# A transformer with a mixture of experts: the top-4 SwiGLU layer computed per chosen expert on sorted rows instead of per expert on all rows

**Profile.** How to read it: one execution, slowest core, us unless ns; L and a number is a source line. 1 busy time by engine, 2 the same in 40 slices (tenths; PEclk the granted TensorE clock), 3 DMA queues, 4 the chain that set the end, 5 groups by cost and what they waited for, 6 DMA issues and landing times. The chain is left out here.

```text
span 2087.9 us, 32595 instructions
## 1 busy us (share of the span) xinstructions
PE 1718.5 (82%) x12058; PEld 1229.9 (59%) x12058; DVE 1137.2 (54%) x2175; ACT 793.2 (38%) x1847; POOL 405.2 (19%) x404
## 2 busy tenths in 40 slices
PE   1999999998585929995999999996886796499977
PEld 0455555555363616664888888885665474266654
DVE  3655455553664254665666666665675223555552
ACT  1244443344271315663333343333663121254440
POOL 0432223320101012000222223221110101222210
PEclk8999999999795968996999999997997798799985
DMA  3200000000501110000111111112331401200000
GB/s 117 84 9 8 8 8 1 1 1 1 188 2 41 46 55 30 24 9 22 59 42 41 40 40 40 45 36 73 111 106 65 149 26 33 67 16 16 9 10 18
DMA packets 68286, 88.57 MB, mean 42 GB/s; under 512 B 9650, under 2 KB 58620, under 8 KB 68096
## 3 DMA queue, kind: packets, MB, share of 16 engines
q1 hardware_dynamic: 66624, 83.20, 12.7%
q0 software_dynamic: 1536, 3.67, 0.6%
HBM read 80.43 MB, written 10.09 MB: 43 GB/s over the span
## 5 line engine op out<-in xcount | busy, mean ns | idle before, releaser
L1030 DVE TENSOR_REDUCE a_nmax<-ps 112x2 f32<-112x750 f32 x192 | 171.3, 934 | 114.0 <-PE ps L864 71.9
L951 ACT ACTIVATE a_probs<-ps,a_nmax 112x375 f32<-112x375 f32 x384 | 189.2, 590 | 11.8 <-DVE a_nmax L1030 11.8
L881 PEld LDWEIGHTS ps<-ident,a_probs 112*125 112x125 f32 x1152 | 145.6, 190 | 65.9 <-issue 45.4
L1583 PE MATMUL ps<-e_x_high,e_w_high 128*114 128x448 f32 (+1 forms) x432 | 160.6, 372 | 23.9 <-DVE e_down_low L1708 14.1
L881 PE MATMUL ps<-ident,a_probs 112*125 112x112 f32 x1152 | 173.1, 287 | 1.1 <-ACT a_probs L951 1.1
L1584 PE MATMUL ps<-e_x_low,e_w_high 128*114 128x448 f32 (+1 forms) x432 | 159.1, 368 | 0.0
L1585 PE MATMUL ps<-e_x_high,e_w_low 128*114 128x448 f32 (+1 forms) x432 | 159.1, 368 | 0.0
L222 PE MATMUL ps<-ident,xn 112*128 112x112 f32 x144 | 29.2, 397 | 152.5 <-DVE xn L182 141.0
L1642 ACT ACTIVATE e_sig<-ps 114x448 f32<-114x448 f32 (+1 forms) x108 | 58.6, 543 | 216.7 <-PE ps L1585 216.7
L1575 POOL TENSOR_TENSOR e_w_low<-e_w_loaded,e_w_high 128x682 fp32r<-128x682 f32 x34 | 62.4, 1860 | 361.3 <-ACT e_w_high L1624 361.3
L958 ACT ACTIVATE a_probsT<-ps 125x336 f32<-125x336 f32 x192 | 76.3, 448 | 137.9 <-PE ps L881 137.9
(11 more groups left out here) (363 smaller groups left out, 3651.5 us busy)
## 6 DMA issues: line engine op xcount, KB each, us to landing
e_w<-in_L_ffn_W SPq DMA_DIRECT2D x16, 1024.0 KB, 9.9
e_w_loaded<-in_L_ffn_W SPq DMA_DIRECT2D x36, 341.0 KB
e_w<-in_L_ffn_w SPq DMA_DIRECT2D x16, 512.0 KB, 8.0
a_cT<-in_ctxT SPq DMA_DIRECT2D x16, 375.0 KB, 3.0
e_down_loaded<-in_L_ffn_W SPq DMA_DIRECT2D x18, 228.0 KB
sorted_x<-in_zeros SPq DMA_DIRECT2D x2, 1792.0 KB, 12.8
e_x_tile<-sorted_x SPq DMA_DIRECT2D x14, 256.0 KB, 2.8
sorted_y<-e_o_tile SPq DMA_DIRECT2D x28, 128.0 KB, 1.7
```

The costliest lines, as they stand in the source:

```text
L881: last = nc.tensor.transpose(ps[0:KT, TURN[at % 2], t * TQ:(t + 1) * TQ], probs[:, at % 8, t * KT:(t + 1) * KT], ident[0:TQ, 0:TQ])
L951: nc.scalar.activation(probs[:, (4 * i + j) % 8, :], ps[0:TQ, j, 0:CK], ACT.Exp, bias=nmax[:, i % 8, j:j + 1]).then_inc(exped, 1)
L1030: nc.vector.tensor_reduce(nmax[:, i % 8, 2 * pair:2 * pair + 2], ps[0:TQ, 2 * pair:2 * pair + 2, 0:CK], AX.X, ALU.max, negate=True).then_i ...
L1583: nc.tensor.matmul(out, left[0], right[0], start=start, stop=False)
```

**Timings so far.**

| what | value |
| --- | --- |
| median time (3 runs, 2085.89 to 2093.02) | 2088.53 us |
| the profiled execution's own time | 2090.05 us |
| its span in the profile | 2087.9 us |
| mean granted TensorE clock (1 is 2.4 GHz) | 0.907 |
| TensorE busy | 1718.5 us (82%), 12058 matmuls |
| VectorE busy | 1137.2 us (54%) |
| ScalarE busy | 793.2 us (38%) |
| GpSimd busy | 405.2 us (19%) |
| weight load of one half expert into `e_w_loaded` | 36 loads of 341.0 KB |
| HBM read, written | 80.43 MB, 10.09 MB |

**Computes.**

```python
def _L1_ffn_ref(x, Wg, routing_bias, W1, W2, W3, Ws1, Ws2, Ws3):
    E, K = (8, 4)
    D = 256
    H = D * 2 * 4 // 3

    def _swiglu(u, w1, w2, w3):
        h = jnp.einsum('...d,hd->...h', u, w1)
        v = jnp.einsum('...d,hd->...h', u, w2)
        return jnp.einsum('...h,dh->...d', jax.nn.sigmoid(h) * h * v, w3)
    gate = jnp.einsum('bsd,ed->bse', x, Wg) + routing_bias
    _, top_idx = jax.lax.top_k(gate, K)
    mask = jax.nn.one_hot(top_idx, E, dtype=gate.dtype).sum(-2)
    masked_gate = jnp.where(mask > 0, gate, -jnp.inf)
    weights = jax.nn.softmax(masked_gate, axis=-1) * mask
    out = _swiglu(x, Ws1, Ws2, Ws3)
    h1 = jnp.einsum('bsd,ehd->ebsh', x, W1)
    h2 = jnp.einsum('bsd,ehd->ebsh', x, W2)
    eo = jnp.einsum('ebsh,edh->ebsd', jax.nn.sigmoid(h1) * h1 * h2, W3)
    return out + jnp.einsum('ebsd,bse->bsd', eo, weights)
```

**Modification.**

`route` and `experts` give way to one stage, `sorted_swiglu`. It first runs the shared expert on seven tiles of 128 tokens in their own order, while VectorE ranks the experts of each token and works out a place for each of the 4 x 896 = 3584 pairs of token and expert, so that each expert's rows begin at a new tile of 128. GpSimd writes the rows to these places in DRAM by 32 indirect DMAs, and 35 more tiles follow. The number of tiles is fixed; those that no expert fills are computed with the last expert's weights. A tile has the tokens on the partitions, so the moving side is the weights (342 or 340 columns, then 256), and the hidden rows are turned by six transposes and the input rows by two. The three-matmul product stays. Split weights lie in a ring of two, whose side is a register's value; from the second expert on GpSimd makes both the high and the low part, once the last tile of the expert two places earlier has left TensorE, and issues the load of the next expert's weights itself. At the end 32 indirect DMAs gather the four results of each token, and VectorE adds them weighted. Two buffers of 43 x 128 rows are filled with zeros during the first attention.

```diff
--- before.py
+++ after.py
...
+SORTED4 = 43 * P
...
-def experts(nc, core, tag, A, xT, gates, y, E, F, tile, swiglu, cut, before):
...
+def sorted_swiglu(nc, core, tag, A, rows, xT, gates, y, xs, ys, before_it):
+
+    ps, ident = core["ps"], core["ident"]
+    E, K, F = 8, 4, 682
+    F_PAD, NF = 768, 6
+    CHUNKS = ((0, 342), (342, 340))
+    SHARED, NT = 7, 35
+    ALL = SHARED + NT
+    sizes = [P] * 5 + [F - 5 * P]
     with ExitStack() as c:
         sb = lambda n, s, t=FP32: c.enter_context(nc.sbuf_tensor(f"{tag}_{n}", s, t))
         sem = lambda n: core["phases"].sem(f"{tag}_{n}")
...
+        loads = [(up_raw[:], A["w12"][E].rearrange("p (k f) -> p k f", k=KD)), (down_raw[:], A["w3"][E].rearrange("p (f d) -> p f d", f=NF)),
...
+        core["phases"].ask(tag, loads)
+        before_it()
+        up_high, up_low = sb("up_high", [P, 2, KD, 2 * F], FP32R), sb("up_low", [P, 2, KD, 2 * F], FP32R)
+        down_high, down_low = sb("down_high", [P, 2, NF, D], FP32R), sb("down_low", [P, 2, NF, D], FP32R)
+        x_tile = sb("x_tile", [P, 3, 2, D])
+        x_high, x_low = sb("x_high", [P, 2, KD, P], FP32R), sb("x_low", [P, 2, KD, P], FP32R)
...
+        sel = sums[0][:, 4:, :]
...
+        back = [rows, up_raw[0:TQ, :, :].rearrange("p k f -> p (k f)")[:, 0:B * D].rearrange("p (b d) -> p b d", d=D),
+                sb("back2", [TQ, B, D]), sb("back3", [TQ, B, D])]
...
         @block.sync
         def _(sp):
...
+            for n in range(2):
+                sp.wait_ge(up_split, 2 * n + 2)
+                sp.dma_start(up_raw[:], A["w12"][n].rearrange("p (k f) -> p k f", k=KD)).then_inc(up_landed, 16)
+                sp.wait_ge(down_split, n + 1)
+                sp.dma_start(down_raw[:], A["w3"][n].rearrange("p (f d) -> p f d", f=NF)).then_inc(down_landed, 16)
+            sp.wait_ge(scattered, 16 * K * B)
+
+            def load(g):
+                if g >= 3:
+                    sp.wait_ge(xT_ready, 2 * (g - 3) + 2)
+                at = (SHARED + 2 * g) * P
+                sp.dma_start(x_tile[:, g % 3, :, :], xs[at:at + 2 * P, :].rearrange("(t p) d -> p t d", p=P)).then_inc(x_landed[g % 3], 16)
+
+            for g in range(3):
+                load(g)
+            for i in range(ALL):
+                g = (i - SHARED) // 2 + 3
+                if i >= SHARED and (i - SHARED) % 2 == 0 and 2 * g < NT:
+                    load(g)
+                sp.wait_ge(stored[i % 4], 16 * (i // 4 + 1))
+                sp.sem_inc(done, 1)
+                if i == SHARED:
+                    sp.dma_start(y[:], ys[0:N, :].rearrange("(b t) d -> t b d", t=TQ)).then_inc(y_landed, 16)
 
         @block.gpsimd
         def _(pool):
...
+            g_ = nc.gpsimd
...
+            pool.wait_ge(slots_ready, 1)
+            for j in range(K):
+                for b in range(B):
+                    g_.indirect_dma_start(xs[:, :], bass.IndirectOffsetOnAxis(slot_id[:, j, b:b + 1], 0), rows[:, b, :], None)\
+                        .then_inc(scattered, 16)
+            pool.wait_ge(tiles_ready, 1)
+
+            def wait_for_tiles(ready, e, k):
+
+                pool.wait_ge(ready, pool.value_load(until_id[0:1, e:e + 1], min_val=SHARED, max_val=ALL))
+                g_.tensor_tensor(idle[:, k:k + 1], idle[:, 0:1], idle[:, 0:1], ALU.mult).then_inc(waited, 1)
+
+            for n in range(1, E):
+                s = (n + 1) % 2
+                if n == 1:
+                    pool.wait_ge(up_landed, 32)
+                    pool.wait_ge(out_ready, SHARED)
+                else:
+                    pool.wait_ge(sw_landed[0], 16 * (n - 1))
+                    wait_for_tiles(out_ready, n - 2, n - 1)
+                for u in range(2):
+                    part = slice(u * F, u * F + F)
+                    g_.tensor_copy(up_high[:, s, :, part], up_raw[:, :, part]).then_inc(up_halved, 1)
+                    pool.wait_ge(up_halved, 2 * n + 2 + u + 1)
+                    g_.tensor_tensor(up_low[:, s, :, part], up_raw[:, :, part], up_high[:, s, :, part].bitcast(FP32), ALU.subtract).then_inc(up_split, 1)
+                pool.wait_ge(up_split, 2 * n + 4)
+                if n + 1 < E:
+                    g_.dma_start(up_raw[:], A["w12"][n + 1].rearrange("p (k f) -> p k f", k=KD)).then_inc(sw_landed[0], 16)
+                if n == 1:
+                    pool.wait_ge(down_landed, 32)
+                else:
+                    pool.wait_ge(sw_landed[1], 16 * (n - 1))
+                g_.tensor_copy(down_high[:, s, :, :], down_raw[:]).then_inc(down_halved, 1)
+                pool.wait_ge(down_halved, n + 2)
+                g_.tensor_tensor(down_low[:, s, :, :], down_raw[:], down_high[:, s, :, :].bitcast(FP32), ALU.subtract).then_inc(down_split, 1)
+                pool.wait_ge(down_split, n + 2)
+                if n + 1 < E:
+                    g_.dma_start(down_raw[:], A["w3"][n + 1].rearrange("p (f d) -> p f d", f=NF)).then_inc(sw_landed[1], 16)
+            pool.wait_ge(scattered, 16 * K * B)
+            for j in range(K):
+                wait_for_tiles(done, K + j, 8 + j)
+                for b in range(B):
+                    g_.indirect_dma_start(back[j][:, b, :], None, ys[:, :], bass.IndirectOffsetOnAxis(slot_id[:, j, b:b + 1], 0))\
+                        .then_inc(gathered[j] if j < K - 1 else gathered[j + b], 16)
 
         @block.tensor
...
+            def turn(i):
+                t = i - SHARED
+                g = t // 2
+                pe.wait_ge(x_landed[g % 3], 16 * (g // 3 + 1))
+                if t:
+                    pe.wait_ge(x_low_ready, i)
+                else:
+                    pe.wait_ge(slots_ready, 1)
+                    pe.wait_ge(tiles_ready, 1)
+                for k in range(KD):
+                    last = nc.tensor.transpose(ps[:, 7, k * P:(k + 1) * P], x_tile[:, g % 3, t % 2, k * P:(k + 1) * P], ident[:])
+                last.then_inc(xT_ready, 1)
...
+            def widen(i):
+                t = i - SHARED
+                if t >= 0:
+                    need[i] = pe.value_load(need_id[0:1, t:t + 1], min_val=2, max_val=E + 1)
+                    side_of[i] = pe.value_load(side_id[0:1, t:t + 1], min_val=0, max_val=1)
+                    pe.wait_ge(up_split, 2 * need[i])
+                else:
+                    pe.wait_ge(up_split, 2)
+                pe.wait_ge(x_low_ready, i + 1)
+                for ch, (at, size) in enumerate(CHUNKS):
+                    if i:
+                        pe.wait_ge(h_ready, 2 * i - 1 + ch)
+                    for u in range(2):
+                        cols = slice(u * F + at, u * F + at + size)
                         for k in range(KD):
...
+                            if t >= 0:
+                                w = [m[:, bass.ds(side_of[i], 1), k, cols].rearrange("p e f -> p (e f)") for m in (up_high, up_low)]
+                            else:
+                                w = [m[:, 0, k, cols] for m in (up_high, up_low)]
+                            last = product(ps[:, 2 * ch + u, 0:size], (x_high[:, i % 2, k, :], x_low[:, i % 2, k, :]), w, k == 0, k == KD - 1)
                     last.then_inc(up_ready, 1)
...
+
+            def hidden(i):
+                pe.wait_ge(h_ready, 2 * i + 2)
+                if i:
+                    pe.wait_ge(h_low_ready, i)
+                for f in range(NF):
+                    last = nc.tensor.transpose(ps[:, 4 + f // 4, (f % 4) * P:(f % 4 + 1) * P], h[:, i % 2, f * P:(f + 1) * P], ident[:])
+                last.then_inc(hT_ready, 1)
+
+            def narrow(i):
+                if i >= SHARED:
+                    pe.wait_ge(down_split, need[i])
+                else:
+                    pe.wait_ge(down_split, 1)
+                pe.wait_ge(h_low_ready, i + 1)
+                if i:
+                    pe.wait_ge(out_copied, i)
+                for f in range(NF):
+                    m = sizes[f]
+                    left = [t[0:m, i % 2, f * P:(f + 1) * P] for t in (h_high, h_low)]
+                    if i >= SHARED:
+                        right = [t[0:m, bass.ds(side_of[i], 1), f, :].rearrange("p e d -> p (e d)") for t in (down_high, down_low)]
+                    else:
+                        right = [t[0:m, 0, f, :] for t in (down_high, down_low)]
+                    last = product(ps[:, 6, 0:D], left, right, f == 0, f == NF - 1)
+                last.then_inc(out_ready, 1)
+
+            logit()
+            for i in range(ALL + 2):
+                if SHARED <= i + 1 < ALL:
+                    turn(i + 1)
+                if i < ALL:
+                    widen(i)
+                if i == 0:
+                    prefix()
+                if 1 <= i <= ALL:
+                    hidden(i - 1)
+                if i >= 2:
+                    narrow(i - 2)
+
+        def split_parts(n):
+
+            s = (n + 1) % 2
+            return [(up_raw[:, :, u * F:u * F + F], up_high[:, s, :, u * F:u * F + F], up_low[:, s, :, u * F:u * F + F]) for u in range(2)] \
...
         @block.scalar
```

(148 more changed lines are left out.)

212 lines of the change are left out of this document (84 added, 128 removed).

**Outcome.** Change in run time: -4.8%.

| what | before | after |
| --- | --- | --- |
| median time (5 runs each) | 2090.2 us (2085.89 to 2093.02) | 1990.51 us (1979.44 to 1994.56) |
| ratio to before, 95% interval | | 0.9515, [0.9486, 0.9544] |
| span of the profiled execution | 2087.9 us | 1977.6 us |
| from the transposes ahead of the router to the last weighted addition | 968.75 to 1433.2, 464.4 us | 960.33 to 1322.0, 361.7 us |
| HBM read, written | 80.43, 10.09 MB | 101.92, 30.54 MB |

The kernel is 4.9% faster, about 100 us by the medians. The profiled execution after is the fastest of its five, and 8.4 us of its lead are there before the changed stage begins (960.33 against 968.75), in code that did not change. So the stage is compared by its own length, which is 102.7 us shorter.

What follows compares the result with a forecast made beforehand. TensorE was taken to bound the changed stage: 42 tiles at about 295 us against 439, plus scatter wait and ring stalls, ending near 1322 instead of 1434 us. So 2088.5 - 110, about 1980 us, range 1945 to 2045.

Steps and rivals of the forecast that it cites:

- The pace of a tile: TensorE in the changed stage: 6.2 us of matmuls plus 0.9 us for eight transposes, about 7.0 us a tile.
- The rival: Register-addressed matmuls keep a 0.22 us floor: a tile takes 10 us, with 60 us of stalls 2105 us; chance of slower 0.06.
- The scatters: 32 scatters of rows to their sorted places, 1.25 us each, 40 us in all, from about 1000 to 1041 us.
- TensorE's wait for the first sorted rows: Between shared and sorted tiles: the first sorted tile can start near 1048 us, some 8 us after the shared tiles.
- The waits on the ring of weights: Every expert of three tiles or fewer makes TensorE wait 5 to 12 us for GpSimd's split weights, about 20 us in all.
- The four passes over the up weights: GpSimd's split of the next expert's 1364 columns: about 12 us, beginning two tiles after that expert has started.
- The end of the stage: Last two tiles' second halves end at 1299 us; with the ring's stalls the stage ends near 1322 instead of 1434.
- The start: Ahead of the products: no saving was claimed; logits were to end near 980 us as before.
- The zero filling: Filling buffers with zeros was to ride on idle DMA queues; no time was added for it.

**Why the prediction was right, and which terms were off.**

The main cause of the measured gain is that TensorE streams fewer columns. Before, 18 half experts of 50,688 columns pass through it, 912,384 in all; after, 42 tiles of 12,792, which is 537,264 or 59%. From TensorE's first product to its last it took 439.2 us before, and the products of the 42 tiles take 265.9: 173 us less. The price of the work is shown by adding tiles: with 56 sorted tiles instead of 35, the count that all rows for all eight experts would need, the time went from 1990.5 to 2138.3 us, 7.0 us a tile, and the kernel was 2.3% slower than before the change. A kernel without sorting would not wait for scattered rows (19.3 us) or for split weights (10.7); with both taken off it is still about 2108 us by estimate, against 2090 for the kernel before. So the new arrangement by itself does not make the kernel faster; the smaller number of tiles, which sorting allows, does.

**The pace of a tile** was forecast as 7.0 us: 6.2 for the matmuls by the old pace of 0.481 ns a column, 0.9 for eight transposes. It is 7.11 us: 6.33 for the matmuls, 0.78 for the transposes (the seven shared tiles need no input transposes). That TensorE's own queue sets this pace was right: with five of six hidden transposes left out a tile took 6.59 us and the kernel 1970.0 us. The rival that matmuls addressed by a register might not go below 0.22 us did not come about: those of 341 columns start 0.16 us apart and those of 256 columns 0.12, nearly as fast per column as before. Its 0.22 us came from the first sparse stage, which runs in plain float32 and not in fp32r, and the trace of the kernel before shows that the register had no part in it. Two rows of its timeline (start us, duration us), the first from the attention, plain float32 with fixed addresses and 256 columns, the second from the sparse stage, with the address in a register and also 256 columns:

```profile
813.51 1.90 PE L834 MATMUL ps<-a_wv,a_cT 128*125 128x256 f32 x8
...
727.57 1.89 PE L1880 MATMUL ps<-e_w,e_hT 128*128 x8
```

Both kinds start 0.216 us apart. The rival's price of 2105 us comes out of 42 tiles of 10 us and 60 us of stalls, 480 us against the old stage of 464; the time ahead of the first product is not in it.

For the clock at its two levels this stage has rows of both. Two windows of the kernel after show them, with the columns window, length, busy time and instructions of the matmuls, the weight loads, VectorE, ScalarE and GpSimd, granted clock, DMA share, GB/s:

```profile
971.00:975.00 4.00, 4.00 (x16) 4.00 (x15) 3.79 (x8) 3.58 (x5) 0.00 (x0) 0.50 0.65 273
...
1101.00:1104.00 3.00, 3.00 (x21) 3.00 (x20) 2.41 (x4) 1.42 (x3) 0.00 (x0) 1.00 0.26 95
```

Both hold the up product and nothing else. The timeline at the same places (start us, duration us, work):

```profile
971.15 0.49 PE L1636 MATMUL ps<-e_up_high,e_x_low 128*128 128x342 f32 x1
971.44 0.49 PE L1634 MATMUL ps<-e_up_high,e_x_high 128*128 128x342 f32 x1
...
1101.12 0.32 PE L1636 MATMUL ps<-e_up_high,e_x_low 128*128 x1
1101.28 0.32 PE L1634 MATMUL ps<-e_up_high,e_x_high 128*128 x1
```

At 1.2 GHz (granted 0.50) such a matmul starts 0.285 us after the one before it, at 2.4 GHz (1.00) 0.156, taken over 22 starts of the row that fills the second window. The Trainium skill, "TensorE: Matmul & The Clock Gate", section "Wait — 56ns, not 53.3ns?", puts the distance of back-to-back matmuls at N / 1.2 GHz for the cold array and N / 2.4 GHz plus about 2.5 ns for the warm one; for 342 columns that is 285 ns and 145 ns by estimate. The slow level agrees to the nanosecond. At the fast level the trace has 156 ns, 8% more, and the measurement decides.

**The scatters** were forecast as 40 us for 32 and took 43.6, about as told. What was off is TensorE's wait for the first sorted rows: 8 us forecast, 16.2 measured. The rows came earlier than forecast, 73 us after the stage's first transposes instead of 79, since the ranking was done sooner (the first scatter starts at 25 us, where the sum had about 31). But TensorE stopped at 57 us, where the sum had the shared tiles end at 71. First, the sum let the shared tiles begin at the old 24.4 us, and they begin at 10.1. Second, TensorE's program has the transposes of the first sorted rows ahead of the last shared tile's up product, so that 4.0 us of ready work waited too. Against both, the shared tiles themselves took some 4 us longer than forecast. With that up product put ahead of the transposes TensorE ran 4.0 us further before it stopped, but 2.3 us of it came back as a wait for hidden rows, and the profiles put the gain at 0.5 to 1.5 us. Without any wait for the scattered rows the stage was 19.3 us shorter: 16.2 of waiting, 1.5 of work at 1.2 GHz behind it, and 1.5 ahead of it that the change does not explain.

**The waits on the ring of weights** were forecast as 20 us in all and are 10.7. These are TensorE's waits for GpSimd to split the next expert's weights, which can begin only when the expert two places earlier is done. The mechanism was right, the sizes were not. The four passes over the up weights, two copies and two subtractions, take 8.9 us, not 12. The price that the forecast started from, 1.86 us for a subtraction of 682 columns, would even give 14.9 for four passes of 1364; here the subtraction of 1364 takes 3.06 to 3.14 us and the copy 1.32. So the expert of three tiles makes TensorE wait only 1.8 us and the one of two tiles 8.8, and there is one wait of each. With no wait for the scattered rows these two waits stayed as they were: they depend on how many tiles the expert in between has.

The Trainium skill, "GPSIMD Engine Reference", section "3.1 Elementwise — side-by-side cycle accounting", measures 4497 ns for a two-input elementwise operation of 2048 float32 on GpSimd. Scaled to 1364 that is 3.0 us by estimate, and this trace's subtraction, 3.06 to 3.14 us, agrees.

**The end of the stage** had a term missing: the sum left about 3 us between TensorE's last work and the end, and nothing for the additions. VectorE's 32 weighted additions take 12.8 us behind the last tile's work and end 9 us after TensorE's last matmul. With 24 of them left out the stage was 9.6 us shorter and the kernel took 1982.6 us.

**The start** had no term of its own in the sum: the first product begins 10.1 us after the transposes ahead of the router instead of 24.4, because the shared expert's weights are split while the router's matmuls run and no product waits for the ranking. Most of these 14 us were not won in the end, since the scattered rows came only 6 us earlier than forecast and TensorE waited for them. The zero filling costs nothing that shows: between 60 and 120 us TensorE is busy 55.73 us in this window after, with 215 GB/s moving, and 55.72 before, with 22.

The account of the stage starts from the 173 us saved on products. Given back are 31 us for transposes (42 x 0.58 and 35 x 0.20), 16.2 for the scattered rows, 10.7 for the split weights, and 8 for the longer tail; the earlier start returns 14. That leaves 121 us where 102.7 were measured. Of the other 19, 5 are TensorE's short waits (2.3 for `h`, 2.1 for its low part, 0.7 for the output copy). Some 9 are matmuls at 1.2 GHz: in six stretches at the start of the products and behind waits, 77 matmuls start 0.285 us (up product) or 0.213 us (down product) apart instead of 0.156 or 0.119. The windows from 971 to 975, 1065.7 to 1070 and 1091.6 to 1094 us, which lie in three of them, have a granted clock of 0.50. The last 4 us or so stay open.

The forecast of 1980 us lay 10 us under the median, and part of that closeness is luck, as its misses cancel. It had 9 us too much for the split weights and left out the 14 us of the earlier start. It had 8 too little for the wait for the rows, 6 for the tail and 5 for the pace of 42 tiles, and nothing for the slow clock (9) and the short waits (5).

**What to carry to other kernels.**

Count columns per engine first, then subtract what the new form adds to the same engine; here 173 us saved on products shrank to 103, and the prices of the largest deductions (transposes, scatters) could be read from a sibling stage of the same kernel. An earlier start of one engine is worth only what the data it meets next arrives earlier: TensorE began its products 14 us sooner and spent most of that waiting for the scattered rows. Look too at where an in-order engine meets its first wait on new data, but follow what moved work does to the engines behind: 4.0 us of ready work ahead of the wait won 0.5 to 1.5 us here. A ring of two gives the engine that fills it only the time of the group in between, so the smallest group sets the wait; and work that needs only early results, such as the first additions here, should not be queued behind the last tile.

**What the runs showed of the hardware.**

Per column, fp32r matmuls of 256, 341 and 448 columns cost nearly the same (0.119, 0.156 and 0.203 us), also with a register in the address of the moving side. Plain float32 matmuls of 256 columns start 0.216 us apart, with a fixed address and with one in a register. The weights of 42 rows in the down product are an exception: at them two starts lie 0.21 and 0.22 us apart instead of 0.12, which is about half of why that product takes 2.50 us and not 2.13; the other half lies at its two ends, beside the transposes.

On GpSimd the copy of 1364 columns from float32 to fp32r took 1.32 us and the two-input subtraction 3.06 to 3.14 us. An indirect DMA of 112 rows occupied it for 0.94 us, and 0.30 us passed until the next, for scatters and gathers alike; three of the 32 scatters took 1.5 to 2.7 us.

The executions of the kernel after spread over 15 us, with mean granted clocks between 0.890 and 0.905; the fastest one has the highest.
